# A Mamba block with hashed experts: ScalarE visits and x1 one unit later, tokens ordered by class, the last expert layer moved

### What is the reference?

```python
x  = layernorm(x_in)                                  # first normalisation
xz = layernorm(x) @ W_in;  u, z = split(xz)           # 256 channels each
u  = silu(causal_conv4(u) + conv_b)
dt_lo, B, C = split(u @ W_xp);  dt = softplus(dt_lo @ W_dt + b_dt)
h_t = exp(dt_t * A) * h_(t-1) + dt_t * u_t * B_t      # 16 states per channel
y_t = sum_n h_t[n] * C_t[n]
y  = (y + u * D_param) * silu(z)
x1 = x_in + x + res_scale * (y @ W_out)
n  = layernorm(x1)                                    # second normalisation
shared = (silu(n @ sw1 + sb1) * (n @ sw3 + sb3)) @ sw2 + sb2
# expert of token t: (11 t + 7919 k) % 8, so it depends on t % 8 (the token's class) alone
routed = mean over k = 0, 1 of gelu(n @ w1[e] + b1[e]) @ w2[e] + b2[e]
out = x1 + (shared + routed) / 2
```

### Which lines change?

ScalarE's Silu visit for u of sequence 1, its second normalisation and its Gelu visit each come one unit later; so does VectorE's x1 with its statistics. The halving of the experts' second weights goes from VectorE to ScalarE, and the bias step comes later. The eviction of the transposed tokens writes them class by class, so that the expert matmuls read contiguous tokens, and the eviction of the feed-forward sum puts them back. The experts' last layer of sequence 2 comes behind the out projection of sequence 3. TensorE gets eight more warm-up matmuls near the start and fourteen fewer in the tail. GpSimd also waits for C before its multiply.

```diff
     "PE": [("warm", 10), ("cols", 0), ... ("u1b", 0), ("warm", 3), ("xd", 0), ("warm", 3),
            ("dt0", 0), ("row0", 0), ("warm", 2), ("row1", 0), ...
 EARLY:
-  PE  11: [("bias", 0), ("hot", 8)]
+  PE  11: [("hot", 8)], 12: [("bias", 0)]
-  DVE 11: [("bias", 0)]
+  DVE 13: [("bias", 0)]
+  ACT 3: [("u", 1)], 12: [("e2h", 0)]      # u of sequence 1 was at 2
-  POOL 13: [("gate0", 0)]
+  POOL 14: [("gate0", 0)]
 FFN:
-  PE  14: ["fo0", "fo1"], 15: ["fo2"]
+  PE  15: ["fo0"], 16: ["fo1", "fo2"]
-  ACT 6: ["xn2"], 13: ["eu"], 15: ["fo"]
+  ACT 7: ["xn2"], 14: ["eu"], 17: ["fo"]
-  DVE 4: ["wo", "ln2"]
+  DVE 5: ["wo", "ln2"]
-  POOL 5: ["fac2"]
+  POOL 6: ["fac2"]
 LAST:
-  PE  ("acc", 3), ("bt", 2), ("wo", 3), ("hot", 24), ("tr2", 3), ...
+  PE  ("acc", 3), ("wo", 3), ("fo1", 2), ("fo2", 2), ("bt", 2), ("hot", 10), ("tr2", 3), ...
-  ACT ("silu", 3), ...
+  ACT ("fo", 2), ("silu", 3), ...
-  DVE ..., ("ln2", 3), ("bt", 2), ("xn2", 3), ...
+  DVE ..., ("ln2", 3), ("xn2", 3), ("bt", 2), ...
...
+        def of_class(v):
+            return v.rearrange("p (j i) -> p j i", j=8)
...
+                if parts(g)[1] == 0:
+                    pool.wait_ge(c_in[p], 16 * (parts(g)[0] + 1))
...
+                elif s == "e2h":
+                    act.wait_ge(in_w_ffn, 16 * 10)
+                    fn(w_e2h[:, :, :], w_e2, ACT.Identity, scale=0.5).then_inc(e2h_ok, 1)
...
-                    fn(xT[:, :], m[:, :], ACT.Identity).then_inc(xT_ok, 1)
+                    fn(of_class(xT[:, :]), m[:, :].rearrange("p (i j) -> p j i", j=8), ACT.Identity).then_inc(xT_ok, 1)
...
-                    fn(fo[:, :], m[:, :], ACT.Identity).then_inc(fo_ok, 1)
+                    fn(fo[:, :].rearrange("p (i j) -> p i j", j=8), m[:, :].rearrange("p (j i) -> p i j", j=8),
+                       ACT.Identity).then_inc(fo_ok, 1)
...
-                                 by_class(xT[:, :])[:, classes_of(e), :], start=True, stop=True)
+                                 of_class(xT[:, :])[:, classes_of(e), :], start=True, stop=True)
...
-                        ins = mm(by_class(m[:, :])[:, classes_of(e), :], w_e2h[:, e, :],
+                        ins = mm(of_class(m[:, :])[:, classes_of(e), :], w_e2h[:, e, :],
...
-                    v.tensor_scalar(w_e2h[:, :, :], w_e2, 0.5, None, ALU.mult).then_inc(e2h_ok, 1)
```

More of the change, by code:

```diff
@@ L32 @@
 PAIRS = N // 2
-WARM = 10
 UNITS = SEQS * N
@@ L55 @@
     "PE": {0: [("dt1", 0)], 4: [("cols2", 0)], 5: [("tr1", 2)], 9: [("tr1", 3)], 10: [("z0", 0), ("z1", 0)],
[L56 to L60, removed]
+           11: [("hot", 8)], 12: [("bias", 0)], 14: [("hot", 12)], 50: [("hot", 12)], 54: [("hot", 8)], 57: [("hot", 4)]},
+    "DVE": {0: [("tr1", 1)], 4: [("cols2", 0)], 13: [("bias", 0)]},
+    "ACT": {1: [("sp1", 0)], 3: [("u", 1)], 4: [("xres", 0)], 5: [("tr1", 2)], 9: [("tr1", 3), ("xres", 1)], 10: [("z", 0)],
+            12: [("e2h", 0)], 13: [("xres", 2)], 14: [("xres", 3)]},
+    "POOL": {2: [("wdt1", 0)], 14: [("gate0", 0)]}, "SP": {},
 }
@@ L123, in order @@
             at = u - N * (c - 1)
-            yield from ((s, c) for s in PROJ[engine].get(at, []) if c >= 1)
+            yield from ((s, c) for s in PROJ[engine].get(at, []) if c >= 1 and (s, c) != ("u", 1))
         for c in range(SEQS):
@@ L608, in _ @@
             mm = nc.tensor.matmul
-            def by_class(v):
-                return v.rearrange("p (i j) -> p j i", j=8)
             def take(step, b):
@@ L658, in _ @@
                     pe.wait_ge(const_ok, 1)
-                    for i in range(WARM):
+                    for i in range(b):
                         mm(yacc[:, 0:128], ident[:, :], ident[:, :], start=True, stop=True)
```

### What did one profiled run look like?

How to read it: one execution, slowest core, us unless ns; L and a number is a source line. 1 busy time by engine, 2 the same in 40 slices (tenths; PEclk the granted TensorE clock), 3 DMA queues, 4 the chain that set the end, 5 groups by cost and what they waited for, 6 DMA issues and landing times.

```text
span 305.9 us, 2899 instructions
## 1 busy us (share of the span) xinstructions
PE 262.3 (86%) x824; PEld 135.6 (44%) x824; DVE 248.7 (81%) x312; ACT 187.8 (61%) x277; POOL 222.8 (73%) x132
## 2 busy tenths in 40 slices
PE   3878998976999988698999869989889587898893
PEld 3423442334563433335544424336456243466762
DVE  1948869997999988989799898997999999973410
ACT  1336776999574839985748279959442647562150
POOL 4073896979899969998879597988797998710300
PEclk9996699998799999699999978899999799999999
DMA  6826992057765000478840021696700100000101
GB/s 190 219 60 225 393 387 95 10 153 250 256 226 215 0 1 9 139 240 300 247 175 0 0 43 56 228 320 233 263 0 2 34 1 1 0 0 3 34 0 34
DMA packets 25484, 38.56 MB, mean 126 GB/s; under 512 B 1710, under 2 KB 8675, under 8 KB 25468
## 3 DMA queue, kind: packets, MB, share of 16 engines
q1 hardware_dynamic: 25088, 38.18, 38.0%
q0 software_dynamic: 96, 0.07, 0.2%
q10 hardware_dynamic: 284, 0.13, 0.1%
HBM read 37.06 MB, written 1.31 MB: 125 GB/s over the span
## 4 chain that ended last, share of the span: by engine, by line
PE 49%; DVE 27%; issue 12%; ACT 9%; DMA 1%; POOL 0%; SPq 0%; DVEq 0%; ACTq 0%
PE yacc L638 17%; DVE h L812 13%; PE bank L690 9%; DVE hc L834 5%; PE bank L742 4%; DVE h_sb L812 3%; PE bank L737 3%; ACT decay L466 2%; PE bank L723 2%; PE yacc L654 2%; PE bank L761 2%; PE bank L753 2%; DMA xin<-in_L_attn_x_dram 1%; ACT L491 1%; PE bank L697 1%
## 5 line engine op out<-in xcount | busy, mean ns | idle before, releaser
L378 POOL TENSOR_TENSOR drive<-wdt,bcbc 128x1024 f32<-128x1024 f32 x63 | 147.4, 2357 | 21.0 <-DVE h L812 13.1
L466 ACT ACTIVATE decay<-dt,a_neg 128x512 f32<-128x512 f32 x128 | 85.8, 686 | 65.1 <-DVE h_sb L812 40.1
L812 DVE TENSOR_TENSOR_SCAN h<-decay,drive 128x512 f32<-128x512 f32 x94 | 110.6, 1215 | 13.9 <-ACT decay L466 11.6
L638 PE MATMUL yacc<-hc,ident 128*128 128x512 f32 x192 | 98.9, 642 | 14.2 <-DVE hc L834 10.4
L638 PEld LDWEIGHTS yacc<-hc,ident 128*128 128x128 f32 x192 | 37.3, 208 | 60.7 <-issue 36.3
L834 DVE TENSOR_TENSOR hc<-h,bcbc 128x1024 f32<-128x1024 f32 x46 | 56.3, 1224 | 1.6
L388 POOL TENSOR_TENSOR hcp<-h_sb,bcbc 128x1024 f32<-128x1024 f32 x16 | 37.6, 2352 | 10.1 <-DVE h_sb L812 10.1
L812 DVE TENSOR_TENSOR_SCAN h_sb<-decay,drive 128x512 f32<-128x512 f32 x32 | 37.3, 1206 | 0.3 <-DVE cols L862 0.2
L690 PE MATMUL bank<-xnT,w_conv 128*128 128x512 f32 x64 | 30.6, 625 | 1.1 <-DVE w_conv L846 1.1
L638 PE MATMUL yacc<-hcp,ident 128*128 128x512 f32 x64 | 30.1, 592 | 0.0
L456 ACT ACT_TABLE_LOAD x18 | 23.1, 1283 | 1.3
(11 more groups left out here) (114 smaller groups left out, 266.1 us busy)
## 6 DMA issues: line engine op xcount, KB each, us to landing
bcbc<-bc_scratch SPq DMA_DIRECT2D x64, 512.0 KB, 5.9
xin<-in_L_attn_x_dram SPq DMA_DIRECT2D x8, 128.0 KB, 4.5
out_dram<-res SPq DMA_DIRECT2D x7, 128.0 KB, 2.5
yd<-in_L_attn_conv_w_dram SPq DMA_DIRECT2D x1, 512.0 KB, 5.0
w_e<-in_L_ffn_w_dram SPq DMA_DIRECT2D x1, 512.0 KB
yg<-in_L_ffn_w_dram SPq DMA_DIRECT2D x1, 512.0 KB
w_s<-in_L_ffn_sw_dram SPq DMA_DIRECT2D x3, 128.0 KB
w_in<-in_L_attn_W_in_dram SPq DMA_DIRECT2D x1, 256.0 KB, 3.8
```

Source lines behind the costliest of these rows:

```text
L378: nc.gpsimd.tensor_tensor(out=drive[:, g % DRIVES], in0=wdt[:, b % 2, hf].unsqueeze(1).broadcast_to([128, 2, T]), in1=bcbc[:, 2 * p:2 * p ...
L466: fn(decay[r % DECAYS][:, :], dt[:, b % 2, hf, :], ACT.Exp, scale=a_neg[:, hf, n:n + 1]).then_inc(decay_ok, 1)
L638: ins = mm(yacc[:, :], ident[:, :], product(g)[:, k], start=(p == 0 and k == 0), stop=(TURN[g] % PAIRS == PAIRS - 1 and k == 1))
L812: v.tensor_tensor_scan((h_sb if on_pool(g) else first)[:, k], decay[r % DECAYS][:, :], drive[:, g % DRIVES, k], 0.0, ALU.mult, ALU.add).th ...
```

### How fast was the old version?

| what | before |
|---|---|
| time, median of 3 runs (lowest to highest) | 307.98 us (307.23 to 308.72) |
| time of the profiled execution | 307.74 us |
| its span | 305.9 us |
| busy: TensorE, VectorE, ScalarE, GpSimd | 86%, 81%, 61%, 73% |
| VectorE idle ahead of x1, sequences 1 and 2 (sequence 0 is in the rows below) | 1.21, 0.22 us |
| VectorE idle ahead of a scan, behind z and the second normalisation, sequences 0 and 1 | 0.96, 1.36 us |
| VectorE idle ahead of a scan, behind the Gelu visit, sequences 1 and 2 (sequence 0 below) | 1.97, 1.97 us |

### What happened to the run time?

New time over old: 0.9669, so faster.

The kernel takes 296.81 us (median of 6 runs, 296.53 to 298.95) where the kernel before takes 307.37 us beside it; the ratio is 0.9669, 95% interval 0.963 to 0.9708. The profiled execution's span fell from 305.9 to 295.2 us, and VectorE's busy time hardly changed (248.7 to 247.1 us): what went is waiting.

| VectorE begins | before, us | after, us | lead, us |
|---|---|---|---|
| the first scan | 26.07 | 26.13 | -0.06 |
| y of sequence 0, second half | 93.43 | 91.11 | 2.32 |
| y of sequence 1, first half | 124.59 | 119.93 | 4.66 |
| y of sequence 1, second half | 155.93 | 151.04 | 4.89 |
| y of sequence 2, first half | 188.29 | 182.53 | 5.76 |

What follows compares the result with a forecast made beforehand. VectorE, busy 81% of the span, was taken to pace the scan, mostly waiting for ScalarE's decays or a PSUM bank otherwise, and TensorE the tail. Terms summing to -16.6 us, with some 3.5 us back, gave 295 us (291 to 300).

Steps and rivals of the forecast that it cites:

- 3.5 us given back: Whole kernel: some 3.5 us come back, as GpSimd has little slack left and later steps of ScalarE crowd each other.
- ScalarE's visit to Silu for u of sequence 1 a unit later: At the start: the scan that stood 2.79 us behind this visit finds its decay ready, -2.8 us.
- The bias step and the scaling: At the start, on VectorE: a 0.94 us wait and 2.07 us scaling of experts' weights go; -1.7 of 3.0 us counted.
- x1 a unit later and the second normalisation behind two more decays: In the sequences: x1 drops waits on TensorE, -2.6 us; the normalisation's move drops most of 0.96 and 1.36, -1.5 us.
- The Gelu visit a unit later: In the sequences: VectorE's 2.00 us decay wait falls to 0.4 in two sequences and vanishes in the third, -5.2 us.
- The experts' last layer behind the out projection: After the last scan: 2.95 us pass before the last accumulation, partly behind this layer; moving it gives -0.9 us.
- The tail's first expert layer: In the tail, paced by TensorE: with contiguous tokens it costs the second layer's 1.95 instead of 3.89 us, -1.9 us.
- The strongest contrary case: ScalarE's stride-8 PSUM reads and longer-held banks cost over a us each per sequence, waits merely move: 311 us; slower, chance 0.02.

### Why the prediction came out, and where its steps missed

The forecast was 295 us (291 to 300), from 16.6 us of removed waits less 3.5 us given back; the kernel went from 307.37 to 296.81 us, so 10.6 us came and 6 of the 16.6 did not. That the sum came so near owes something to luck: the 3.5 us were set aside for another cause than the one that acted. The main cause is the one that was foreseen: VectorE, which paces the scan, no longer waits where ScalarE's visits to other tables and TensorE's out projection held it. Its scans waited 11.6 us for decays before and 5.6 us after. Put back alone, x1 with the second normalisation costs 4.3 us (301.06 us), the Gelu visit 3.1 us (299.95 us), and the experts' last layer of sequence 2 ahead of the last accumulation 1.6 us (298.42 us). These three make 9.0 of the 10.6 us by medians. That is no exact account: the runs of one of these kernels lie up to 4.5 us apart, and the clock fell at different places in them. From the second unit of the scan to the last step the profiled executions lost 3.5, 3.1 and 1.4 us.

Step by step:

- **ScalarE's visit to Silu for u of sequence 1 a unit later, -2.8 us: mis-sized.** The wait of 2.79 us went, but VectorE gained 1.3 us: the next step waited 1.11 us for TensorE, which ran at half clock from 28 to 36 us and only then caught up with the convolution and the accumulations, and the copy ahead of it took 2.37 instead of 1.77 us. The prediction looked at VectorE and ScalarE there and not at TensorE. With the visit put back alone a wait of 2.86 us returned, VectorE was 1.3 us later behind it, and the kernel took 296.25 us all the same: in the profiled execution a later fall of the clock did not happen, which made up for the loss. Over the whole kernel this move is worth nothing that can be measured.
- **The bias step and the scaling, -1.7 us: 1.1 by the traces.** The decay held by the Silu visit came 1.57 us late, close to what was counted, and VectorE had gained 1.6 us a unit later. But the copy of the bias still stands in VectorE's row, 0.5 us with the gap behind it, at its new place. This part was not run by itself.
- **x1 a unit later and the second normalisation behind two more decays, -2.6 and -1.5 us: right together.** Put back alone they cost 4.3 us in the median and 3.5 us in the trace, the latter with the clock holding at a place where it fell in the kernel after. In the kernel after, the 1.21 us of sequence 1 are nevertheless cancelled by a new wait of 1.78 us for a decay, behind ScalarE's visit for u of sequence 3.
- **The Gelu visit a unit later, -5.2 us: the waits went as foreseen, the gain held in one sequence of three.** In two sequences the wait fell to 0.38 us, as estimated. In the first of them a new wait of 1.15 us for TensorE's accumulation ate most of it: with the visit put back alone, VectorE waited 1.72 us for the decay and not at all for the accumulation, and was 0.1 us later. In the second the visit's old place cost 1.3 us. In the third sequence the 2.0 us were counted as gained, yet TensorE sets the last accumulation there: with the visit put back alone, VectorE waited 1.73 us more for its decay and 1.85 us less for the accumulation. The 3.1 us that the old place cost in the median are thus some 1.5 us of these waits and, in the profiled execution, 1.1 us at a fall of the clock in sequence 1.
- **The experts' last layer behind the out projection, -0.9 us: mis-sized and for another reason.** VectorE's wait for the last accumulation did not shrink, it grew from 2.95 to 3.53 us, for VectorE comes earlier to a TensorE that works 7.1 us without a pause. With the layer put back ahead of the accumulation it was 5.31 us, and VectorE was 1.8 us later; the move is what lets the gains ahead of it through. Both terms of this stretch, the third Gelu visit's 2.0 us and this 0.9, brought 1.5 us of lead between them (7.36 to 8.87).
- **The tail's first expert layer, -1.9 us: right.** It takes 1.95 instead of 3.89 us. The Trainium skill says on the page SBUF — State Buffer, in the section "Door 1: The DMA port swizzle (why `[64,N]` ≈ `[32,N]`)", that a strided read is free only while it stays within a small line of SBUF; the traces agree, every eighth float32 costing twice the time. The same section says that any non-contiguous access to PSUM slows matmuls significantly; here the measurement differs: the second layer wrote every eighth column of PSUM before and contiguous columns after, and 16 of its matmuls took 1.95 us both times.
- **3.5 us given back, by GpSimd's lack of slack and by ScalarE's own crowding: the wrong cause, and too little.** Behind a gap of 0.79 us at 33.85 us, which the kernel before has too (0.95), VectorE's timeline shows no wait for GpSimd's drives; GpSimd shows only in the copy of the routing rows, 0.6 us longer than before, which ends 0.1 us behind a multiply on GpSimd. The waits that came back stand behind TensorE: 1.11 and 1.15 us and the grown one ahead of the last accumulation directly, and 1.78 us for a decay that ScalarE made late because it had waited 2.41 us for TensorE's convolution. Some 0.9 us more (0.73 and 0.19) are for decays behind the Softplus visit, which fits the crowding of ScalarE's steps that was foreseen.
- **Not counted: TensorE's wait ahead of the gates of sequence 0.** It fell from 1.18 to 0.50 us. In the kernel before it stands behind a stretch at a granted clock of 0.50, 126 to 130 us.

What a fall of the clock costs can be read for sequence 0. The contiguous first expert layer is short there, TensorE idles 1.97 us behind it, and in the kernel after the granted clock then falls to 0.50, which is 1.2 GHz: four matmuls take 3.41 instead of 1.98 us. In four other profiled executions the clock stayed at 2.4 GHz there, four matmuls took 1.98 us and the 1.15 us wait was gone. In three of them VectorE's way from the gates of sequence 0 to x1 of sequence 1 is the same as in the kernel after, and in each it took 1.7 us less. So a fall there costs 1.7 us.

What decides whether the clock falls is less clear. It held with eight matmuls of zeros in that idle and with the tokens' old order, whose longer layer fills it; but it also held in two executions with the same idle, one with ScalarE's visit for u of sequence 1 and one with x1 put back. So it is not shown that the short layer, and not chance, brought the fall. The tokens' order, worth 1.9 us in the tail, was worth only 0.7 us in all (297.51 us with the old order), which fits a fall in some executions. The matmuls of zeros won nothing in the median (297.26 us); in the one profiled execution of that kernel the clock fell at the same point of sequence 2's feed-forward. The wait behind the visit for u of sequence 3 was still 1.3 us where the clock had held. TensorE's convolution for that visit comes late, but whether because of the later experts' last layer or because VectorE now arrives earlier was not tried.

The strongest contrary case, ScalarE's stride-8 reads of PSUM costing over a us per sequence, did not come: the eviction of the transposed tokens takes 597 ns in both kernels. Some waits did move to later steps, but the kernel got 10.6 us faster.

### What carries over to other kernels?

Before a removed wait is counted, look at the engine that is next to set the pace at that point. Here the waits at x1 of sequence 0 and the tail's first expert layer brought what was counted, while the visit for u of sequence 1, the Gelu visits of the first and the third sequence and the last accumulation lost half or more of theirs, mostly to a busy TensorE.

A step that stands on an in-order engine just ahead of a link that the chain waits for can go behind that link: the experts' last layer cost 1.4 us, to the end of the trace, where it stood ahead of the last accumulation.

A shorter step on one engine gains only where that engine, or one that waits for it, sets the pace. The same shorter expert layer was worth 1.9 us in the tail, and in the scan it left an idle stretch, behind which a fall of the clock cost 1.7 us in some executions.

### What did the runs show of the hardware?

The clock's fall is not decided by the idle time around it alone. Around sequence 0's first expert layer, TensorE idled 0.92 us ahead of the accumulation before it and 1.97 us behind it in five of the profiled executions; the granted clock fell to 0.50 in three of them (the kernel after, the Gelu visit put back, the experts' last layer of sequence 2 put back) and stayed at 1.00 in two (the visit for u of sequence 1 put back, x1 put back). In the kernel after itself, the same two idles stand around that layer in sequences 1 and 2, and the clock held there. The runs of the kernel after lie at 296.5 to 297.0 us (four) and 298.8 to 299.0 us (two), a distance not far from the 1.7 us of one such fall; that the one makes the other was not shown, and the profiled execution, in which that fall is seen, is of the four.

The eight warm-up matmuls added near the start did not remove the stretch at half clock there: from 28 to 35 us the clock was 0.50 both before and after.

VectorE's copy of the routing rows took 1.77, 2.37 and 1.70 us in three kernels (before, after, and after with the visit for u of sequence 1 put back), and each time it ended about 0.1 us behind the end of a multiply on GpSimd: in the kernel after at 47.07 us, where three multiplies in a row end at an estimated 46.96 for the second (42.29 us and two thirds of 7.00). The Trainium skill says on the page SBUF — State Buffer, in the section "Who interferes with whom", that VectorE's copies can need the port pair that GpSimd uses, and that the second to come then waits for the whole instruction; these durations agree with that.
